# A delta-rule decoder layer: the 16-row level of a triangular inverse by tiles, the mask on GpSimd, and four smaller moves

**Profiler page.** The page is one execution under the profiler, slowest core; times in us unless marked ns, Lnnn a source line. Parts: engine busy times, 40 slices in busy tenths (PEclk is TensorE's granted clock), DMA queues, the critical chain, the costliest instruction groups (busy, mean ns, idle before and its releaser), DMA issues.

```text
span 2086.9 us, 40246 instructions
## 1 busy us (share of the span) xinstructions
PE 1975.0 (95%) x13954; PEld 1614.3 (77%) x13954; DVE 1202.8 (58%) x2128; ACT 930.4 (45%) x2955; POOL 789.4 (38%) x1152
## 2 busy tenths in 40 slices
PE   5899999999999999999999999999999699999999
PEld 3688888888888888888888888888888475657574
DVE  5656565656666666656565666666664443434433
ACT  2455554646364555555464636454554321312121
POOL 1254454646363635445464636363544100000000
PEclk9899999999999999999999999999998899999999
DMA  3011111111010101011111101010104412112110
GB/s 98 16 37 26 32 38 23 33 27 36 20 40 20 40 20 35 24 32 38 23 33 26 36 21 40 20 40 20 35 23 140 141 41 80 51 53 79 39 41 20
DMA packets 220094, 85.42 MB, mean 41 GB/s; under 512 B 138320, under 2 KB 204240, under 8 KB 219280
## 3 DMA queue, kind: packets, MB, share of 16 engines
q1 hardware_dynamic: 220048, 84.83, 16.1%
HBM read 57.28 MB, written 27.53 MB: 41 GB/s over the span
## 4 chain that ended last, share of the span: by engine, by line
PE 55%; issue 20%; DVE 18%; POOL 4%; ACT 1%; DMA 1%; DVEq 0%; POOLq 0%; ACTq 0%; SPq 0%
PE bank L552 26%; PE bank L862 4%; DVE kT L1405 3%; DVE vT L1405 3%; PE bank L674 3%; PE bank L809 2%; DVE t L1478 2%; PE bank L819 2%; POOL o_rstd L1804 2%; DVE tT L1476 2%; POOL pT L1734 2%; DVE tT L1467 2%; PE bank L777 2%; PE bank L766 2%; PE bank L803 1%
## 5 line engine op out<-in xcount | busy, mean ns | idle before, releaser
L552 PE MATMUL bank<-x_hi,w_hi 128*128 128x512 f32 x1024 | 425.7, 416 | 20.3 <-DVE k_tok L1437 11.9
L552 PE MATMUL bank<-x_lo,w_hi 128*128 128x512 f32 x1024 | 405.9, 396 | 0.0
L552 PE MATMUL bank<-x_hi,w_lo 128*128 128x512 f32 x1024 | 405.6, 396 | 0.0
L552 PEld LDWEIGHTS bank<-x_hi,w_hi 128*128 128x128 f32 x1024 | 193.6, 189 | 64.7 <-DVE k_tok L1437 15.1
L552 PEld LDWEIGHTS bank<-x_hi,w_lo 128*128 128x128 f32 x1024 | 193.4, 189 | 39.7
L552 PEld LDWEIGHTS bank<-x_lo,w_hi 128*128 128x128 f32 x1024 | 194.1, 190 | 31.2
L1405 DVE SCALAR_TENSOR_TENSOR qT<-bank,cw,qT 128x511 f32<-128x511 f32 (+2 forms) x192 | 143.4, 747 | 68.1 <-ACT qT L1045 63.5
L1836 POOL TENSOR_TENSOR rstd<-ve,mhalf 128x1 f32<-128x1 f32 x32 | 17.4, 543 | 389.8 <-DVE ve L1581 389.8
L1405 DVE SCALAR_TENSOR_TENSOR vT<-bank,cw,vT 128x511 f32<-128x511 f32 (+2 forms) x192 | 143.4, 747 | 24.2 <-ACT vT L1045 19.7
L1405 DVE SCALAR_TENSOR_TENSOR kT<-bank,cw,kT 128x511 f32<-128x511 f32 (+2 forms) x192 | 142.6, 743 | 8.4 <-ACT kT L1045 3.9
L1203 ACT ACTIVATE o_tmp<-bank 128x128 f32<-128x128 f32 x256 | 67.2, 277 | 173.0 <-PE bank L826 173.0
(11 more groups left out here) (226 smaller groups left out, 4712.1 us busy)
## 6 DMA issues: line engine op xcount, KB each, us to landing
w_raw<-in_w_heads SPq DMA_DIRECT2D x64, 256.0 KB, 2.8
o_d<-og SPq DMA_DIRECT2D x64, 256.0 KB, 2.6
o_raw<-o_d SPq DMA_DIRECT2D x16, 1024.0 KB, 6.1
x_in<-in_x SPq DMA_DIRECT2D x16, 256.0 KB, 3.6
blkN_d<-nT SPq DMA_DIRECT2D x64, 64.0 KB, 2.0
t<-blkT_d SPq DMA_DIRECT2D x64, 64.0 KB, 2.4
wo_raw<-in_w_out SPq DMA_DIRECT2D x4, 1024.0 KB, 9.4
x_res<-in_x SPq DMA_DIRECT2D x16, 256.0 KB, 2.8
```

The lines of the kernel that those rows point to most:

```text
L552: last = mm(bank[bk][:, :], w[:, kind % 2, d, :], xx[:, d, b * S:(b + 1) * S], start=(n == 0), stop=(n == 3 * ND - 1))
```

**Timings so far.**

- measured time, median of 3: 2086.55 us (2083.49 to 2087.86)
- profiled execution: 2088.67 us, span 2086.9 us
- TensorE (PE) busy: 1975.0 us, 95%
- VectorE (DVE), ScalarE (ACT), GpSimd (POOL) busy: 58%, 45%, 38%
- granted TensorE clock: 0.985 of full
- level-16 merge: products of L703 and L714, busy: 65.8 and 66.9 us
- product with the mask, L602, busy: 25.3 us

**Computes.**

```python
q, k, v = silu(causal_conv4(x @ Wqkv))          # 16 heads of 128, B = 4, S = 512
q, k = l2norm(q) * 128**-0.5, l2norm(k)
beta = sigmoid(x @ Wb); g = softplus(x @ Wa + dt_bias) * -exp(A_log)
def step(M, (q_t, k_t, v_t, b_t, g_t)):         # per head, over the tokens
    M = M * exp(g_t)
    Mk = k_t @ M
    M = M + outer(k_t, (v_t - Mk) * b_t)
    return M, q_t @ M
out = rmsnorm(scan(step)) * norm_w * silu(x @ Wz)
x = x + out @ Wout
```

**Modification.**

- Level 16: 64 products per step act on the 16x16 blocks inside the four 32x32 diagonal tiles, straight from `nT`, `t32` and `tT`; the results sit in four banks. ScalarE copies the first step's results; ScalarE and VectorE write the second's, negated, into `tT`, and VectorE transposes.
- The decay mask: GpSimd clears the wrong half of `pT` by index after the block solve, in place of a third product that added -30000 ahead of the exponential.
- The scale vector of the keys takes an addition with a product and a reciprocal, in place of an addition, a reciprocal and a product; `beta_inv` is kept in place of `beta`.
- The convolution of the last value sequence, and the gating of the head before, come after the four `nT` steps.
- TensorE's 16 heads are written out; the other engines keep their loops. The order of the filling projections, query-key products and joins changes.

```diff
-FILL = ((0, 6), (7, 7), (7, 7), (7, 7))
-JOIN_FILL = (4, 2, 3, 3)
+FILL = ((0, 6), (9, 9), (9, 9), (9, 9))
+JOIN_FILL = (7, 2, 2, 1)
...
+    TILES = [slice(j * PAIR, j * PAIR + PAIR) for j in range(NPAIR)]
+    TILE_BANK = (2, 3, 4, 6)
+
+    def tiny(j, rows, half, c, b):
+
+        at = half * S // 2 + (c * B + b) * BLK
+        return bank[TILE_BANK[j]][rows, at:at + BLK]
...
-                    mm(bank[3][:, :], after_r[:, :], lo, start=False, stop=False)
-                    mm(bank[3][:, :], ident_r[:, :], neg_r[:, :].unsqueeze(1).to_broadcast([P, B, P]),
-                       start=False, stop=True).then_inc(decay_mm, 1)
+                    mm(bank[3][:, :], after_r[:, :], lo, start=False, stop=True).then_inc(decay_mm, 1)
...
-                    for b in range(B):
-                        last = mm(grid(3 + c % 2)[:, b, :], x0[:, (c + 1) % 2, b, :], t32[:, b, c, :], start=True, stop=True)
-                    last.then_inc(y_mrg, 1)
...
+                def join16_y():
+
                     pe.wait_ge(t32_in, 64 * h + 64)
...
+                    for c in range(NC):
+                        for b in range(B):
+                            for j, t in enumerate(TILES):
+                                s = slice(t.start, t.start + BLK)
+                                last = mm(tiny(j, t, 0, c, b), nT[s, b, c, t], t32[s, b, c, s], start=True, stop=True)
+                    last.then_inc(y16_mm, 1)
+
+                def join16_z():
+                    pe.wait_ge(y16_done, h + 1)
+                    pe.wait_ge(tT_done, 4 * h + 4)
+                    hold(pe, "pe")
+                    for c in range(NC):
+                        for b in range(B):
+                            for j, t in enumerate(TILES):
+                                s = slice(t.start, t.start + BLK)
+                                last = mm(tiny(j, s, 1, c, b), y16[t, c, b, :], tT[t, b, c, t.start + BLK:t.stop],
+                                          start=True, stop=True)
+                    last.then_inc(z16_mm, 1)
...
+                qk(0)
+                qk(1)
+                join16_y()
+                ahead(JOIN_FILL[0])
+                join16_z()
+                qk(2)
+                qk(3)
+                ahead(JOIN_FILL[1])
                 join32_y(0)
-                ahead(JOIN_FILL[0])
+                ahead(JOIN_FILL[2])
                 join32_y(1)
                 join32_z(0)
-                ahead(JOIN_FILL[1])
+                ahead(JOIN_FILL[3])
                 join32_z(1)
                 join64_y(0)
-                ahead(JOIN_FILL[2])
                 join64_y(1)
                 join64_z(0)
-                ahead(JOIN_FILL[3])
                 join64_z(1)
...
-            head(0, True, True)
-            with pe.Fori(1, H - 1) as h:
-                head(h, False, True)
-            head(H - 1, False, False)
+            for h in range(H):
+                head(h, h == 0, h < H - 1)
...
-                    ts(k_sqe[:, :, c], k_sq[:, :, c], EPS_L2, None, ALU.add).then_inc(kvec_step, 1)
-                    dve.wait_ge(kvec_step, 8 * h + 2 * c + 1)
-                    nc.vector.reciprocal(k_inv[:, :, c], k_sqe[:, :, c]).then_inc(kvec_step, 1)
-                    dve.wait_ge(kvec_step, 8 * h + 2 * c + 2)
-                    dve.wait_ge(head_vecs, 3 * h + 3)
-                    tt(cvec[:, :, c], k_inv[:, :, c], beta_h[:, :, c], ALU.mult).then_inc(cvec_done, 1)
+                        dve.wait_ge(head_vecs, 3 * h + 3)
+                    stt(k_inv[:, :, c], k_sq[:, :, c], EPS_L2, beta_inv_h[:, :, c], ALU.add, ALU.mult).then_inc(kvec_step, 1)
+                    dve.wait_ge(kvec_step, 5 * h + c + 1)
+                    nc.vector.reciprocal(cvec[:, :, c], k_inv[:, :, c]).then_inc(cvec_done, 1)
...
-                    if c == 1:
-                        if not first:
-                            gated(h - 1, NC - 1)
-                        conv(h, V_, 3)
-
+
+                if not first:
+                    gated(h - 1, NC - 1)
+                conv(h, V_, 3)
...
+                for c in range(NC):
+                    nc.gpsimd.affine_select(out=pT[:, :, c, :], in_=pT[:, :, c, :], compare_op=ALU.is_ge, fill=0.0, base=0,
+                                            pattern=[[0, B], [1, P]], channel_multiplier=-1).then_inc(masked, 1)
```

More of the change, by code:

```diff
@@ L53 @@
 EPS_RMS = 1e-6
-MASKED = -30000.0
 K_, V_, Q_, Z_ = range(4)
@@ L61 @@
 NJ = len(JOBS)
-AHEAD, FIRST = 7, 2
+AHEAD = 7
 JOB_BANK = [{Q_: (0, 3, 0, 3)[b], Z_: 1}.get(kind, job % 2) for job, (kind, b) in enumerate(JOBS)]
-FILL = ((0, 6), (7, 7), (7, 7), (7, 7))
-JOIN_FILL = (4, 2, 3, 3)
+FILL = ((0, 6), (9, 9), (9, 9), (9, 9))
+JOIN_FILL = (7, 2, 2, 1)
 HALVES = 2
@@ L103, in layer @@
     ident = sb("ident", [P, P])
-    ident_r = sb("ident_r", [P, P], F32R)
     tri = sb("tri", [P, P])
@@ L107, in layer @@
     ones_r = sb("ones_r", [P, P], F32R)
-    neg_r = sb("neg_r", [P, P], F32R)
-    upper = sb("upper", [P, P])
     normw = sb("normw", [P, 1])
@@ L116, in layer @@
     cw = sb("cw", [P, 3, TAPS])
-    beta = sb("beta", [P, H, B, NC])
+    beta_inv = sb("beta_inv", [P, H, B, NC])
     g_hi = sb("g_hi", [P, H, B, NC], F32R)
     g_lo = sb("g_lo", [P, H, B, NC], F32R)
-    beta_h = sb("beta_h", [P, B, NC])
+    beta_inv_h = sb("beta_inv_h", [P, B, NC])
     ghi_h = sb("ghi_h", [P, B, NC])
@@ L160, in layer @@
     gt = [gt_0, at(place["y1"][0], "gt_1", [P, 2, B, P], F32R)]
+    y16 = at(place["y1"][0], "y16", [P, NC, B, BLK])
     y32 = at(place["gt_0"][0], "y32", [P, NC, B, PAIR])
@@ L163, in layer @@
     blkT = at(place["w1"][0], "blkT", [P, BLK, BLK])
-    x0 = at(place["w1"][0], "x0", [P, 2, B, P])
     assert 2 * NPAIR * UNITS == P
@@ L293, in layer @@
         sem(n) for n in ("blkT_zero", "blkN_out", "blkN_in", "inv_set", "sub_step", "blkT_out", "t32_in", "tT_done", "t32_done"))
-    x0_done, y_mrg, y_copied, z_mrg, merged = (
-        sem(n) for n in ("x0_done", "y_mrg", "y_copied", "z_mrg", "merged"))
+    y16_mm, y16_done, z16_mm, z16_done = (sem(n) for n in ("y16_mm", "y16_done", "z16_mm", "z16_done"))
+    masked = sem("masked")
     y32_mm, y32_done, z32_mm, z32_done, z32n_done, y64_mm, y64_done, z64_mm, inverse_done = (
@@ L332, in layer, with tinies @@
     SUB = 2 * (BLK - 1)
-    MERGES = NC
+    TILES = [slice(j * PAIR, j * PAIR + PAIR) for j in range(NPAIR)]
[3 more added lines that the diff above has]
+        return bank[TILE_BANK[j]][rows, at:at + BLK]
+    def tinies(j, rows, half):
+        return bank[TILE_BANK[j]][rows, half * S // 2:half * S // 2 + UNITS * BLK].rearrange("p (c b s) -> p c b s", c=NC, b=B)
     def front_bank(g, j):
@@ L339, in back_bank @@
     def back_bank(g, j):
-        return 5 + 2 * ((g + j) % 2)
+        return (2, 6)[(g + j) % 2]
     def half_bank(g):
-        return (2, 6)[g]
+        return (5, 7)[g]
     def small(bk, rows, i, b):
@@ L415, in head @@
                 hold(sp, "sp")
-                sp.wait_ge(z_mrg, MERGES * h)
+                sp.wait_ge(z16_mm, h)
                 for k in range(NPAIR):
@@ L680, in head @@
                     kind, b = JOBS[job]
+                    if job == NJ - 1:
+                        ahead(3 * ND)
+                        q_transpose(b - 1)
                     whole_job(h, job)
@@ L684, in head @@
                         if b:
[L685 to L695, removed]
-                    pe.wait_ge(t32_in, 64 * h + 64)
[L697 to L701, removed]
-                    for b in range(B):
-                        last = mm(grid(3 + c % 2)[:, b, :], x0[:, (c + 1) % 2, b, :], t32[:, b, c, :], start=True, stop=True)
-                    last.then_inc(y_mrg, 1)
@@ L706, in merge_z @@
[L706 to L721, removed]
+                            q_transpose(b if job == NJ - 1 else b - 1)
+                def join16_y():
+                    pe.wait_ge(t32_in, 64 * h + 64)
+                    pe.wait_ge(conv_done, 12 * h + 12)
+                    pe.wait_ge(gam_done, 4 * h + 4)
+                    pe.wait_ge(nv_done, 4 * h + 4)
+                    pe.wait_ge(qsq_done, 4 * h + 4)
+                    hold(pe, "pe")
[5 more added lines that the diff above has]
+                    last.then_inc(y16_mm, 1)
@@ L724, in join32_y @@
                 def join32_y(g):
                     pe.wait_ge(t32_done, 4 * h + 2 * g + 2)
-                    pe.wait_ge(y_copied, MERGES * h + MERGES)
                     if g and not more:
@@ L740, in join32_z @@
                     pe.wait_ge(y32_done, 2 * h + g + 1)
-                    pe.wait_ge(merged, MERGES * h + MERGES)
                     if g and not more:
@@ L757, in join64_y @@
                     pe.wait_ge(z32n_done, 2 * h + g + 1)
[L758 to L761, removed]
+                    if g == 0:
+                        pe.wait_ge(pT_done, 4 * h + 4)
                     hold(pe, "pe")
@@ L812, in head @@
                     if c:
-                        pe.wait_ge(inverse_done, 2 * h + 2)
```

(110 more changed lines are left out.)

**Predicted.** TensorE, busy almost without a gap, was taken to set the pace. Savings of 48 (join), 15 (mask product) and 18 us (k_tok waits), less 16 us of new waits, made 65 us, so 2021 us; range 1993 to 2058 us.

**Effect.** The kernel now needs 2.5% less time.

The changed kernel takes 2035.84 us (median of 4, 2026.22 to 2039.13); the ratio to the kernel before is 0.9751, 95% interval 0.9732 to 0.9769. It is 51 us faster. The forecast was 2021 us with a range of 1993 to 2058 us.

A forecast was written before the change was run, and what follows sets the result against it.

The forecast's parts named there:

- The join takes 3.3 to 5.6 us a head in place of 7.4: Level-16 join on TensorE: 3.3 to 5.6 us a head against the merge's 7.4; 48 us saved over 16 heads.
- The mask product and half of the k_tok waits, 33 us: Decay group: dropping the mask product saves 15 us; clearing VectorE's way to k_tok saves half of TensorE's waits, 18 us.
- The written-out heads move no product: TensorE's heads written out: claimed to move no product, with no term of its own in the sum.
- 1 us of new waits a head, 16 us: Joins: two round trips behind little fill, and later joins losing fill, add 1 us of waits a head, 16 us.
- The rival, small products at the pace of the 64x64 ones (71 ns a record): Level-16 join: 18.2 us a head, 10.8 more than the merge; kernel about 2226 us; chance of slower 0.05.

**Why the prediction came close, and where it was wrong.**

**The main cause.** The kernel is 51 us faster because TensorE, which sets the pace, has 60 us less to do (1975.0 to 1915.2 us busy). Its waits for `k_tok`, the key tile that VectorE copies out, fell from 35.4 to 3.5 us, but other waits took their place and its idle time as a whole rose by 4.6 us. The gain isn't larger because about as much was given back to the loading of TensorE's code: with the second step of the level-16 join cut to one unit, the same work took 1957.2 us in a loop that stayed loaded and 2020.3 us written out. The three decay parts (mask, scale vector, value convolution) gave 26.6 us alone and 36.2 us on top of the rest; the tiles, the new order and the written-out heads without them 15.4 us.

**"The join takes 3.3 to 5.6 us a head in place of 7.4": the term was mis-sized, on the safe side.** The first step's 128 records took 1.25 us, both steps 2.5 us, about 10 ns a record where 13 to 22 had been read from the 32x32 joins. That is a saving of 4.9 us a head, 78 us in 16 heads, where 48 were counted. The old merge's 7.4 us were given as 128 records; they are 64, two for each of 32 products. That count isn't used in the sum.

**"The mask product and half of the k_tok waits, 33 us".** Alone on the kernel before, the three parts gave 26.6 us: 11.1 us of waits for `k_tok` stayed, a transpose waited 8.4 us longer for VectorE, and the wait for the value tile `vT` rose from 0.4 to 6.2 us. In the full change the waits for `k_tok` fell to 3.5 us, and the parts are worth 36.2 us, so 33 lies between the two. Why they are worth more there isn't shown. The fills may be a reason: from the second chunk on the recurrence has 9 projection products in each gap, before 7; they weren't changed alone.

**"The written-out heads move no product", so no cost: this step failed.** With the tiles a head has 612 products, before 520. Code arrives in packets of 16,384 bytes; the kernel before moved 26 of them (0.43 MB), as its loop kept its code, the changed one 129 (2.11 MB). TensorE had 21.9 us of gaps without a releaser in the heads, before 1.4. Behind small products such a gap often came with a fall of the granted clock to half: in one head 128 small records, four projection products and a gap of 1.14 us were followed by a clock of 0.50, and a 128x512 product took 0.63 us in place of 0.40. Over 14 heads the clock fell eight times at or behind a gap and six times behind a wait of 1.1 to 2.2 us for the solved blocks; before, not once. Its mean went from 0.985 to 0.958. Worked out from these means, 171 us of the span ran at half clock, 63 before (twice the missing share times the span), which costs up to 54 us. It shows head by head: 90.3 us for one with no fall, 97.2 us for the longest, 93.2 in the mean, 96.9 before.

Putting TensorE back in a loop didn't help: 2089.3 us, since the body of 612 products was loaded anew in each pass (2.41 MB), with a gap of up to 2.2 us behind the jump back. A body of 552 products stayed loaded (0.44 MB), the gaps in the heads went down to 2.5 us, and the clock fell in 2 of 14 heads, where the same work written out had a fall in 13. So given the tiles, writing out was worth 53 us (2089.3 to 2035.8), while on the kernel before it cost 11 us (2098.4, ratio 1.007).

**"1 us of new waits a head, 16 us".** The named reasons, short fills and round trips, are small: 1.7 us for the copy between the two steps. What stands in their place is 11.8 us for the transfer of the solved blocks, 7.1 us for `vT`, and the 21.9 us of gaps. The wait for `vT` comes with the decay parts: 6.2 us with them alone, 0.4 without them. The sum came within 15 us because an undersized gain met an unseen loss, which is luck. A rough account, with the 63 us taken over from the two shortened kernels (2020.3 less 1957.2): 78 us of the join less 63 leaves 15, near the 15.4 us that the tiles gained without the decay parts.

**The rival, small products at the pace of the 64x64 ones (71 ns a record), didn't occur**: about 10 ns.

The Trainium skill, "Runtime: NRT & Kernel Launch", section "Instruction fetch mechanics", says that TensorE holds 128 KiB of code, 2048 instructions, refilled in blocks of 16 KiB. The trace agrees: every packet of the code queue has 16,384 bytes, and written out a head of 520, 552 or 612 products takes 6.1, 6.7 or 7.6 packets, the largest close to the eight that make 128 KiB, and it is the one that didn't stay loaded as a loop. The same section says that a taken branch out of a window of two blocks has to fetch its target first. The gap at the jump of the longer loop agrees, but the loops of 520 and 552 products jumped back over more than two blocks without a packet, and there the measurement decides. The same section calls the cost of crossing a block mostly hidden. With full-size products it nearly was (written out, 2.3 us of gaps in the heads); with the small ones it wasn't, and there the measured 21.9 us decide.

The Trainium skill, "TensorE: Matmul & The Clock Gate", Part 1, says that the clock is granted by how busy the array has lately been, at half or full rate only. The trace agrees: the windows read 1.00 and 0.50, and a value in between only where the fall or the rise lies in the window.

**What to carry to other kernels.**

Before writing a loop out, or making its body longer, read the bytes on the code queue: if they grow with the number of passes, the code no longer stays loaded, and small, quick instructions are where the loading shows. Don't price a gap of TensorE at its own length alone: look at the granted clock in the microseconds behind it. If the body is slightly too long, shortening it may be worth more than the work that made it longer: here 60 products fewer a head gave 132 us in the loop (2089.3 to 1957.2), where written out the same cut gave 15.5 us (2035.8 to 2020.3). That kernel leaves work out; a body with the small tiles that does all the work and stays loaded wasn't built.

**What the runs showed of the hardware that was not expected.**

- A loop of 552 products a head stayed loaded and one of 612 didn't: 0.44 and 2.41 MB on the code queue. Where between them the limit lies wasn't tried.
- Products on 16 rows, four tiles in turn, went at 9 to 10 ns a record (128 in 1.25 us), faster than the 32x32 ones, two tiles in turn, of the first 32-row join (32 in 0.69 us).
- A short gap comes with a fall of the clock in one place and not in another. The kernel before waited 1.54 us for `k_tok` up to 777.99 us between full-size products and its clock stayed at 1.00. In the changed kernel a gap of 1.14 us behind a burst of small products and four large ones came with a fall to 0.50; one of 1.12 us, also behind a burst and a few larger products, did not. The first step's burst without a gap behind it left the clock at 1.00.
